# Destination logits gathered during the first stage, segment ids broadcast by TensorE, edge weights normalised ahead of the products, rows copied out by ScalarE

## The edit

The destination logits of all 80 tiles are gathered into one SBUF table. 72 of the gathers are issued by GpSimd in the first stage, each when the part of node_table that it reads has been written; the last 8 follow the edge stage's fourth group of row gathers. The reciprocal standard deviation of the first stage moves from GpSimd to a square root on ScalarE and a reciprocal on VectorE. In the edge stage TensorE broadcasts the destination ids of a tile into PSUM (`dst_rows`), in place of a DMA, and VectorE makes `same` for four tiles at once. TensorE sums the weights of a segment ahead of the products (`weight_sums`), VectorE divides the weights, and ScalarE copies the finished rows, all 768 columns at once. ScalarE also takes the copies of the weights and sums. The flags are transposed for all groups at once, before the first group.

```diff
+            def dst_table(k):
+
+                if k >= 4:
+                    g.wait_ge(e_tab[k % 4], 16 * (k // 4))
+                if k < ET - LATE:
+                    landed = g.value_load(need[P - 1:P, k:k + 1], min_val=16, max_val=16 * TABLES)
+                    g.wait_ge(a_out, landed)
+                else:
+                    g.wait_ge(a_out, 16 * TABLES)
+                g.sem_inc(go, 1)
+                g.indirect_dma_start(
+                    out=tga[:, k, :], out_offset=None, in_=node_table[:, :],
+                    in_offset=bass.IndirectOffsetOnAxis(ap=dst_i[:, k:k + 1], axis=0)).then_inc(e_tab[k % 4], 16)
...
+            for k in range(ET - LATE):
+                dst_table(k)
...
-                    g.wait_ge(e_sc, n - 3)
-                    g.sem_inc(go, 1)
-                for j in range(EG):
-                    t = n * EG + j
-                    g.indirect_dma_start(
-                        out=tg_d[:, n % 4, j, :], out_offset=None, in_=node_table[:, :],
-                        in_offset=bass.IndirectOffsetOnAxis(ap=dst_i[:, t:t + 1], axis=0))\
-                        .then_inc(e_tab[n % 4], 16)
...
+                if n == 3:
+                    for k in range(ET - LATE, ET):
+                        dst_table(k)
...
+            def dst_rows(n):
+
+                if n >= 1:
+                    pe.wait_ge(e_same, n)
+                for j in range(EG):
+                    t = n * EG + j
+                    last = mm(bank(7, P, j * P), ident[0:ET, t:t + 1].broadcast_to([ET, P]), e_dstf[:, :],
+                              start=True, stop=True)
+                last.then_inc(e_row, 1)
...
+            def weight_sums(n):
+
+                pe.wait_ge(e_em, n + 1)
+                pe.wait_ge(e_lm, 2 * n + 1)
+                pe.wait_ge(e_same, n + 1)
+                for j in range(EG):
+                    last = mm(bank(5, H, (2 * EG + j) * H), same[:, n % 2, j, :], eem[:, n % 2, j, :],
+                              start=True, stop=True)
+                last.then_inc(e_l, 1)
...
+            dst_rows(0)
+            pe.wait_ge(e_flag_ev, 1)
             logits_out(0)
+            dst_rows(1)
             weights_back(0)
+            histogram(0)
+            weight_sums(0)
             for n in range(GROUPS):
-                t0 = n * EG
+                t0, more = n * EG, n + 1 < GROUPS
                 tile_sums(t0)
-                if n + 1 < GROUPS:
+                if more:
                     logits_out(n + 1)
                 tile_sums(t0 + 1)
+                if n + 2 < GROUPS:
+                    dst_rows(n + 2)
+                if more:
+                    weights_back(n + 1)
                 tile_sums(t0 + 2)
-                if n + 1 < GROUPS:
-                    weights_back(n + 1)
+                if more:
+                    histogram(n + 1)
+                    weight_sums(n + 1)
                 tile_sums(t0 + 3)
...
+            def deviation(st):
+                b = st.ring(2)
+                act.wait_ge(a_mv, st.t + 1)
+                nc.scalar.activation(mva[:, b, 2:3], mva[:, b, 1:2], ACT.Sqrt, bias=kc[:, 1:2]).then_inc(a_rstd, 1)
+
             def stats_step(st):
                 b = st.ring(2)
+                if not (isinstance(st.t, int) and st.t == FULL):
+                    deviation(st.shift(1))
...
+                if st.slot == 4 and st.after(NU):
+                    act.wait_ge(a_out, 16 * st.lap)
...
+            def weights_and_maxima(n):
+
+                act.wait_ge(e_back, n + 1)
+                if n >= 2:
+                    act.wait_ge(e_al, n - 1)
+                    act.wait_ge(e_l, n - 1)
+                    act.wait_ge(e_z, (n - 1) * EG)
+                copy(eem[:, n % 2, :, :].rearrange("p k h -> p (k h)"), bank(5, EG * H)).then_inc(e_em, 1)
+                copy(lm[:, n % 2, :, H:2 * H], bank(5, EG * H, EG * H).rearrange("p (k h) -> p k h", h=H))\
+                    .then_inc(e_lm, 1)
+
+            def sums_of_weights(n):
+                act.wait_ge(e_rl, n + 1)
+                copy(lm[:, n % 2, :, 0:H], bank(5, EG * H, 2 * EG * H).rearrange("p (k h) -> p k h", h=H))\
+                    .then_inc(e_lm, 1)
+
+            def rows_out(t):
+                n, j, b = t // EG, t % EG, t % 2
+                act.wait_ge(e_lm, 2 * n + 2)
                 if t >= 4:
                     act.wait_ge(e_out[j], 16 * (t // 4))
-                copy(zo[:, j, D + H:ROW], eem[:, t // EG % 2, 1, j, :])
-                act.wait_ge(e_lcp, t + 1)
-                for h in range(HV, H):
-                    last = nc.scalar.activation(zo[:, j, h * DH:(h + 1) * DH],
-                                                bank(2 * b + 1, DH, (h - HV) * DH), ACT.Copy, scale=rl[:, b, h:h + 1])
-                last.then_inc(e_za, 1)
-
-            flags_of(0)
+                copy(zo[:, j, D:ROW], lm[:, n % 2, j, :])
+                act.wait_ge(e_mm, t + 1)
+                copy(zo[:, j, 0:D], bank(2 * b, D)).then_inc(e_z, 1)
...
+            def same_of_group(n):
+                t0 = n * EG
+                dve.wait_ge(e_row, n + 1)
+                if n >= 2:
+                    dve.wait_ge(e_mm, (n - 1) * EG)
+                v.tensor_tensor(same[:, n % 2, :, :], bank(7).rearrange("p (k e) -> p k e", k=EG),
+                                dst_f[:, t0:t0 + EG].unsqueeze(2).broadcast_to([P, EG, P]), ALU.is_equal)\
+                    .then_inc(e_same, 1)
...
+            def normalise_weights(n):
+                dve.wait_ge(e_l, n + 1)
+                v.reciprocal(rl[:, :, :].rearrange("p k h -> p (k h)"), bank(5, EG * H, 2 * EG * H)).then_inc(e_rl, 1)
+                dve.wait_ge(e_rl, n + 1)
+                dve.wait_ge(e_em, n + 1)
+                v.tensor_tensor(al[:, n % 2, :, :], eem[:, n % 2, :, :], rl[:, :, :], ALU.mult).then_inc(e_al, 1)
+
+            def scaled_row(t):
                 n, j = t // EG, t % EG
                 if t >= EG:
                     dve.wait_ge(e_mm, t - EG + 1)
-                v.tensor_scalar(same[:, j, :], dst_row[:, n % 2, j * P:(j + 1) * P], dst_f[:, t:t + 1], None,
-                                ALU.is_equal).then_inc(e_same, 1)
                 v.tensor_tensor(
-                    vv[:, j, 0:D].rearrange("p (c i d) -> p c i d", i=2, d=DH),
+                    vv[:, j, :].rearrange("p (c i d) -> p c i d", i=2, d=DH),
                     xg[:, t % XR, :].rearrange("p (c f) -> p c f", f=FC)[:, :, 0:2 * DH]
                     .rearrange("p c (i d) -> p c i d", i=2),
-                    eem[:, n % 2, 0, j, :].rearrange("p (c i) -> p c i", i=2).unsqueeze(3)
+                    al[:, n % 2, j, :].rearrange("p (c i) -> p c i", i=2).unsqueeze(3)
                     .broadcast_to([P, C, 2, DH]), ALU.mult).then_inc(e_vv, 1)
 
-            def sums(t):
-                j, b = t % EG, t % 2
-                dve.wait_ge(e_mm, t + 1)
-                v.reciprocal(rl[:, b, :], bank(2 * b + 1, H, D - 512))
-                if t >= 4:
-                    dve.wait_ge(e_out[j], 16 * (t // 4))
-                v.tensor_copy(zo[:, j, D:D + H], bank(2 * b + 1, H, D - 512)).then_inc(e_lcp, 1)
-                dve.wait_ge(e_lcp, t + 1)
-                v.tensor_tensor(zo[:, j, 0:HV * DH].rearrange("p (h d) -> p h d", h=HV),
-                                bank(2 * b).rearrange("p (h d) -> p h d", d=DH),
-                                rl[:, b, 0:HV].unsqueeze(2).broadcast_to([P, HV, DH]), ALU.mult).then_inc(e_z, 1)
-
+            same_of_group(0)
             logits_of_group(0)
             maxima_of_group(0)
-            weights_of_group(0)
+            hot_of_group(0)
+            normalise_weights(0)
             for n in range(GROUPS):
-                t0 = n * EG
-                dve.wait_ge(e_row[n % 2], 16 * (n // 2 + 1))
-                dve.wait_ge(e_em, n + 1)
-                rows(t0)
-                rows(t0 + 1)
-                if n + 1 < GROUPS:
+                t0, more = n * EG, n + 1 < GROUPS
+                dve.wait_ge(e_al, n + 1)
+                scaled_row(t0)
+                if more:
                     logits_of_group(n + 1)
-                rows(t0 + 2)
-                sums(t0)
-                if n + 1 < GROUPS:
+                    same_of_group(n + 1)
+                scaled_row(t0 + 1)
+                if more:
                     maxima_of_group(n + 1)
-                rows(t0 + 3)
-                sums(t0 + 1)
-                sums(t0 + 2)
-                if n + 1 < GROUPS:
-                    weights_of_group(n + 1)
-                sums(t0 + 3)
+                scaled_row(t0 + 2)
+                if more:
+                    hot_of_group(n + 1)
+                scaled_row(t0 + 3)
+                if more:
+                    normalise_weights(n + 1)
```

More of the change, by code:

```diff
@@ L84, in build @@
     GROUPS = ET // EG
-    HV = 512 // DH
+    LATE = 8
     PAD_NODE = ET * P - 1
@@ L105, in build @@
     XR = 4 * EG
-    VW = D + H
+    TABLES = FULL // LAP + 1
```

(136 more changed lines are left out.)

36 lines of the change are left out of this document (6 added, 30 removed).

## The computation

```python
hh = layernorm(x).reshape(n, H, D)
ft = einsum('nhd,ed->nhe', hh, W_fc)
a1, a2 = einsum('nhd,hd->nh', ft, attn_l), einsum('nhd,hd->nh', ft, attn_r)
e = leaky_relu(a1[src] + a2[dst], 0.2)
m = segment_max(e, dst)
ee = exp(e - m[dst])
alpha = ee / segment_sum(ee, dst)[dst]
agg = segment_sum(alpha[:, :, None] * ft[src], dst)
x = x + relu(einsum('nhd,ed->nhe', hh, W_res) + agg)
x = x + soft_moe(layernorm(x))
```

## Where the time went without the edit

| what | value |
|---|---|
| measured, median of 3 | 1164.8 us |
| profiled execution, and its span | 1164.09 us, 1162.3 us |
| busy over the span | PE 77%, DVE 77%, ACT 48%, POOL 38% |
| DMA over the span | 315.21 MB, mean 271 GB/s |
| matmul of same with 512 columns of vv, mean of a record (two to a product) | 687 ns |
| ScalarE copy of 128x768 from PSUM (haT), mean | 811 ns |
| ScalarE division of 64 columns (zo), mean, four a tile | 321 ns |
| indirect DMA of the destination logits (tg_d) on POOL, 80 of them | 78.3 us busy |
| indirect DMA of the source rows (xg) on POOL, 80 of them | 77.9 us busy |

### Profiler output for the unedited kernel

How to read it: one execution, slowest core, us unless ns; L and a number is a source line. 1 busy time by engine, 2 the same in 40 slices (tenths; PEclk the granted TensorE clock), 3 DMA queues, 4 the chain that set the end, 5 groups by cost and what they waited for, 6 DMA issues and landing times.

```text
span 1162.3 us, 24718 instructions
## 1 busy us (share of the span) xinstructions
PE 896.5 (77%) x7462; PEld 702.0 (60%) x7475; DVE 890.0 (77%) x1889; ACT 558.0 (48%) x1323; POOL 446.8 (38%) x751
## 2 busy tenths in 40 slices
PE   2888888446666667449999999999999966767767
PEld 1888888422333333238888888888888744534434
DVE  5787777359898988519999999999999857375545
ACT  1666666424444434217766676667666612122211
POOL 2332322377777750025544445555444431000000
PEclk9999999869989998659999999999999977989898
DMA  3899999569999994687666656555555469999999
GB/s 123 284 326 327 330 331 331 185 214 310 316 330 325 333 332 163 245 300 234 208 202 201 199 187 200 193 185 193 179 183 191 143 230 399 400 396 410 414 415 381
DMA packets 124496, 315.21 MB, mean 271 GB/s; under 512 B 26124, under 2 KB 27640, under 8 KB 124442
## 3 DMA queue, kind: packets, MB, share of 16 engines
q1 hardware_dynamic: 90922, 241.37, 57.7%
q0 software_dynamic: 15488, 51.24, 14.7%
q10 hardware_dynamic: 18032, 21.93, 5.2%
HBM read 202.80 MB, written 126.49 MB: 283 GB/s over the span
## 4 chain that ended last, share of the span: by engine, by line
DVE 42%; PE 18%; issue 15%; DMA 14%; ACT 3%; POOL 2%; DVEq 1%; ACTq 1%; SPq 1%; POOLq 0%
DVE gat L1459 7%; DVE x L1462 6%; DMA xa<-x 6%; DVE vv L1315 6%; DMA out<-xo 4%; DVE bnn L1464 3%; PE ps L964 3%; PE ps L728 3%; PE ps L738 2%; DVE uu L1476 2%; DVE bnn L1465 2%; PE ps L947 2%; PE ps L782 2%; PE ps L932 2%; DMA xo<-x_dram 2%
## 5 line engine op out<-in xcount | busy, mean ns | idle before, releaser
L782 PE MATMUL ps<-vv,same 128*128 128x512 f32 x160 | 96.4, 687 | 69.8 <-DVE vv L1315 43.2
L872 PE MATMUL ps<-wres,hnT 128*128 128x128 f32 x948 | 121.6, 279 | 1.8 <-ACT hnT L984 1.8
L728 PE MATMUL ps<-wfc,haT 128*128 128x132 f32 x948 | 120.9, 277 | 0.4 <-ACT table L984 0.4
L1569 DVE TENSOR_TENSOR xo<-ps,xo 128x768 f32<-128x768 f32 x79 | 75.5, 958 | 58.2 <-PE ps L964 50.0
L872 PEld LDWEIGHTS ps<-wres,hnT 128*128 128x128 f32 x948 | 114.5, 195 | 2.6 <-ACT hnT L984 2.6
L835 PE MATMUL ps<-slT,uT 128*128 128x64 f32 x948 | 114.8, 271 | 0.9 <-ACT uT L984 0.9
L619 POOL DMA_INDIRECT agg<-seg_rows,ixn x80 | 87.8, 1098 | 71.7 <-POOL ixn L616 64.8
L728 PEld LDWEIGHTS ps<-wfc,haT 128*128 128x128 f32 x948 | 113.0, 191 | 1.3 <-issue 0.6
L835 PEld LDWEIGHTS ps<-slT,uT 128*128 128x128 f32 x948 | 112.1, 192 | 1.3 <-ACT uT L984 1.3
L984 ACT ACTIVATE haT<-ps 128x768 f32<-128x768 f32 x79 | 64.1, 811 | 78.1 <-PE ps L738 78.1
L1053 ACT ACTIVATE zo<-ps,rl 128x64 f32<-128x64 f32 x320 | 74.2, 321 | 55.2 <-DVE zo L1328 55.2
(11 more groups left out here) (236 smaller groups left out, 2067.0 us busy)
## 6 DMA issues: line engine op xcount, KB each, us to landing
wr<-w SPq DMA_DIRECT2D x32, 1152.0 KB, 13.6
seg_rows<-zo SPq DMA_DIRECT2D x80, 396.0 KB, 5.3
node_rows<-frow SPq DMA_DIRECT2D x78, 396.0 KB, 3.8
xn<-x SPq DMA_DIRECT2D x79, 384.0 KB, 3.4
xa<-x SPq DMA_DIRECT2D x78, 384.0 KB, 4.5
x_dram<-x SPq DMA_DIRECT2D x78, 384.0 KB, 2.5
out<-xo SPq DMA_DIRECT2D x78, 384.0 KB, 12.3
xo<-x_dram ACTq DMA_DIRECT2D x54, 384.0 KB, 13.3
```

The source lines that it names most:

```text
L728: last = mm(bank(4 + 2 * b + c // 3, FC, c % 3 * FC), haT[:, b, c * P:(c + 1) * P], wfc[:, c, :], start=True, stop=True)
L782: mm(bank(2 * b), same[:, j, :], vv[:, j, 0:512], start=True, stop=True)
L872: last = mm(bank(3, P, c * P), hnT[:, c * P:(c + 1) * P], wres[:, :], start=True, stop=True)
```

## Expected

The prediction took VectorE to bound the edge stage. Twenty groups 2 us shorter (40 us less), a first group 5 to 8 us earlier and 6 us added in the first stage gave about -41 us: 1124 us, range 1104 to 1146.

## Timing with the edit

The edit saved 2.7% of the run time.

The changed kernel takes 1133.3 us (median of 4 runs, 1132.5 to 1133.5) against 1165.6 us (median of 4): 32.3 us less, a ratio of 0.9729 with a 95% interval of 0.9709 to 0.9749. The profiled execution has a span of 1131.7 us, 30.6 us less than the 1162.3 us of before.

A forecast was written before the change was run, and what follows sets the result against it.

The forecast's parts named there:

- the pace of the twenty groups: Edge stage: each group of four tiles falls from about 11.5 to 9.5 us, 40 us less over twenty groups.
- VectorE sets the pace: Edge stage before the change: VectorE, 17.7 of 20 us busy, was taken as the limit at about 11.5 us a group.
- The new pace: Edge stage after the change: 9.5 us a group, with VectorE's work 7.6 us and TensorE's 8 to 9.5 us.
- the loop: Edge stage after the change: dependency path from weight sums over the division and first `vv` back to products; no separate size.
- DMA term: Edge stage: DMA must still move 3.2 MB a group, 9.8 us at 326 to 331 GB/s.
- terms for TensorE: Edge stage, per group: broadcasts about 0.9 us, small sums about 0.8, products 1.4 to 1.7 a tile; given as 8 to 9.5.
- The first stage: First stage: 72 gathers of small packets and a square root in ScalarE's order add 6 us.
- The start of the edge stage: Before the first group: only its row gathers are needed, with no wait for the table; 5 to 8 us less.
- The way to the slower side: First stage: small packets and ScalarE's waits stretch 79 steps by 0.8 us, 63 us, giving about 1183 us; slower, chance 0.06.

## Afterwards

### Why the prediction was right in its direction, and nearly in its size

The forecast was 1124 us in a range of 1104 to 1146 us; 1133.3 us was measured, 32.3 us below the kernel before instead of 41. The mechanism was right. That the sum came within 10 us is in part luck, since terms that were off in both directions stand against each other, as told below: the pace of the twenty groups was worth 52 us and not the 40 that were forecast, and a hole, the first stage, the start of the edge stage and the end of the kernel took back more than that.

**The main cause.** The gain is made in the edge stage: a group of four tiles takes 8.87 us instead of 11.47, and from the first to the last weighted row `vv` it takes 185.4 instead of 228.4 us. It needs both halves of the change. With the first-stage half alone (the early gathers, and the square root on ScalarE) the kernel took 1164.7 us, ratio 1.0006, because VectorE's old work still took 11.43 us a group. With the new edge stage alone and the gathers left in it, it took 1194.8 us, 2.7% slower than before, because GpSimd's eight issues then took 12.7 us a group. Together they give 1133.3 us. The work taken off VectorE is the source of the gain (its busy time a group falls from some 10.2 to 7.0 us, worked out from 17.7 of 20 and 31.7 of 40 us), and halving GpSimd's issues is the condition for it. How the gain divides among the divisions, the small operations and `same` was not tried.

**VectorE sets the pace.** The prediction said that VectorE, 17.7 of 20 us busy, was the limit before. That was right, as the kernel with the first-stage half alone shows: with only four issues a group, GpSimd stood waiting for `vv` for 78.1 us between 300 and 430 us, and the pace did not move.

**The new pace.** It summed VectorE's work to 7.6 us, TensorE's to 8 to 9.5 us, named the loop from the weight sums over the division and the first `vv` back to the products, put DMA at 9.8 us, and took 9.5 us a group, less than its own DMA term. Its terms for TensorE as listed (0.9, 0.8 and four times 1.4 to 1.7) add up to 7.3 to 8.5 us; measured were some 8.3 us (37.4 of 40 us, at 8.87 a group), and 7.0 us of VectorE. The mechanism was right and the size cautious: 8.87 us, with VectorE waiting 1.50 us a group for the weight sums. The last groups, with no issue of GpSimd and a DMA share of 0.53 (420 to 440 us), kept this pace, so neither of those sets it. The DMA term was too high: the 326 to 331 GB/s of a nearly full stretch were no ceiling, since the steady part moves 367 GB/s. Twenty groups gain 52 us by this, not 40.

**What was left out: a hole of 9.57 us.** The prediction did not follow the last eight destination gathers. They stand in GpSimd's queue after the fourth group's row gathers and hold it from 259.5 to 276.6 us, so the fifth group's rows come late and VectorE stands for 9.57 us. After TensorE had stood for 8.47 us its granted clock was 0.50 from 288 to 294 us and 0.83 on the mean over 280 to 320 us, two records of a product of 512 columns took 2.07 us instead of 1.12, and the next group took 12.9 us. With the eight gathers spread over eight groups the hole was gone, the edge stage took 177.0 us and the kernel 1128.3 us (1123.3 to 1131.6). So the edge stage of the changed kernel gave 43 us, not 52.

**The first stage: 12.7 us later, not 6.** This term was mis-sized by half. The prediction named both causes, small packets in a stage whose DMA is 0.98 busy and a square root in ScalarE's order. The last products of that stage started at 218.3 us before and at 231.0 us after; with the square root, the clearing and the waits but without the early gathers they started at 225.4 us, and with none of these at 220.5 us in the new edge stage's kernel. Each part costs some 5 us, and 2.2 us (220.5 against 218.3) are there without either. Whether it is the packets or the order of the queues by which the gathers cost this was not tried. The first products also start 2.7 us later (28.0 us instead of 25.2).

**The start of the edge stage.** It was forecast 5 to 8 us shorter and is 3.9 us shorter (19.3 us instead of 23.2, from the last product to the first `vv`). The first group needs only its row gathers; with the old edge stage behind them this way took 17.0 us, so the early gathers are worth some 6 us here. The new edge stage has more steps before its first `vv` (among them the weight sums and the division) and takes some 2 us of them back.

**What stays open.** After the last `vv` the changed kernel is 3.7 us longer. The node stage is the same; the expert layer, whose code is the same, takes 4.9 us more (111.5 us instead of 106.6, from the last node tile to the first output tile). In six other traces this stretch took 106.6 to 113.5 us. No run was made for it.

**The way to the slower side.** The prediction's way, a first stage stretched by 63 us, did not come. The real danger was another: without the early gathers the kernel with the new edge stage is 31 us slower than the kernel before. The prediction took GpSimd's issues at the old trace's 1.25 us throughout and did not ask what the new order of VectorE's work does to them.

### What to carry to other kernels

When two engines have limits that lie close together (here VectorE 11.5 us a group and GpSimd eight issues at 1.25 us, so 10.0 us), relief on one is worth only the distance to the other, and the other's limit can rise by the change itself: ask for each half alone what it would do. Where VectorE's long operations with both inputs in SBUF come to stand back to back, GpSimd's issues have to be timed again under the new order. A gather that is not needed soon should not stand as a block in front of one that is: eight in a row cost 17 us of GpSimd's queue and a hole of 9.6 us.

### What the runs showed of the hardware

An indirect DMA issued by GpSimd took about 0.95 us when VectorE was idle or had an input in PSUM. It took up to 3.55 us when it began inside a run of long VectorE operations with both inputs in SBUF. Of the 49 issues between 300 and 408 us in the changed kernel, 35 began inside such a run (a weighted row `vv` alone, or `vv`, the histogram's operands `hot_lo` and `hot_hi`, and `vv`), and each ended 0.81 to 0.83 us after the run's end; the 14 others took 0.95 us. In one group, for example, the run's last `vv` ends at 323.96 + 0.94 = 324.90 us, and the issue at 322.18 + 3.55 = 325.73 us. With the new edge stage alone 43 of 134 issues between 262 and 480 us began inside such a run and took 2.1 us on the mean. In the kernel before, the longest such runs were one `vv` (0.95 us) and `hot_lo` with `hot_hi` (1.1 us), and the row gathers took 0.97 us on the mean (77.9 us for 80).

Leaving out two of the four operations of the long run (`hot_lo` and `hot_hi`), in the kernel with the new edge stage alone and its eight issues a group, showed that this is cause and not company: the longest issue fell from 3.55 to 2.54 us, and the edge stage from 252.0 to 235.5 us. Two inputs in SBUF are not the whole condition: with the new edge stage alone the nine issues that began in one of the short operations on logits and weights `sc`, `lk` and `al` (48 columns, 0.2 us) took 0.94 to 0.95 us. What makes the difference was not tried.

The Trainium skill's page "SBUF — State Buffer", section "Who interferes with whom", says that a VectorE instruction with two SBUF inputs contends with a GpSimd instruction that reads SBUF; its section "Summary: rules for kernel authors" adds that the later of the two blocks fully until the first has finished. The traces agree for a run of one `vv`, with 0.81 to 0.83 us from its end to the issue's end; in the run of four the issue waited for the whole run. That an issue counts as reading SBUF was not tested. The first section also reports a test in which `tensor_tensor` did not stall a DMA; here `tensor_tensor` operations held the issues, and the measurement decides.

A second point concerns the DMA share. In the steady part of the changed kernel's edge stage it is 1.00 at 367 GB/s, and in the first stage of the kernel before 0.98 at 331 GB/s: a full share is no fixed rate, and here the rate of one stage was not the ceiling of another.
